# Where VectorE rescales the quantised rows in two FFN stages, and which engine normalises x

**Profiler page.** The page is one execution under the profiler, slowest core; times in us unless marked ns, Lnnn a source line. Parts: engine busy times, 40 slices in busy tenths (PEclk is TensorE's granted clock), DMA queues, the critical chain, the costliest instruction groups (busy, mean ns, idle before and its releaser), DMA issues.

```text
span 539.1 us, 9561 instructions; the slowest of 8 cores (535.7 to 539.1 us)
## 1 busy us (share of the span) xinstructions
PE 483.2 (90%) x3290; PEld 328.8 (61%) x3308; DVE 420.5 (78%) x951; ACT 256.8 (48%) x592; POOL 261.4 (48%) x397
## 2 busy tenths in 40 slices
PE   3987988889898998999999789999999988999996
PEld 3876977777876665666666645444544325666664
DVE  0899999999786989876458978996778533898965
ACT  2644466565353121225677455666567773212121
POOL 3489899999834656766753004000000120666541
PEclk9999899999999999999999999999999999999999
DMA  7940000000003000000000000000000000000000
GB/s 203 266 94 2 1 2 0 2 2 1 1 1 79 2 0 1 1 0 1 1 0 2 2 2 2 2 2 1 1 2 2 2 2 0 1 10 10 21 10 30
DMA packets 8129, 10.32 MB, mean 19 GB/s; under 512 B 969, under 2 KB 7634, under 8 KB 8018
## 3 DMA queue, kind: packets, MB, share of 16 engines
q1 hardware_dynamic: 8082, 9.71, 6.9%
HBM read 8.60 MB, written 1.05 MB: 18 GB/s over the span
## 4 chain that ended last, share of the span: by engine, by line
PE 47%; DVE 24%; POOL 16%; issue 7%; ACT 4%; DMA 0%; DVEq 0%; POOLq 0%; ACTq 0%
PE att_OT_ps L2380 6%; PE att_ST L2363 5%; PE ffn_shared_ps L778 5%; PE att_MX L1962 4%; PE ffn_up_ps L659 4%; POOL gla_kk L1352 3%; POOL gla_ks L1353 3%; DVE att_maxes L2203 3%; PE ffn_gate_ps L659 3%; POOL gla_prod L1335 3%; DVE front_xn L218 2%; PE ffn_hT_ps L744 2%; POOL att_QT L1381 2%; PE ffn_gate_ps L677 2%; DVE ffn_hq L166 2%
## 5 line engine op out<-in xcount | busy, mean ns | idle before, releaser
L2317 ACT ACTIVATE att_PT<-att_ST 128x512 f32<-128x512 f32 (+3 forms) x192 | 83.1, 494 | 31.8 <-PE att_ST L2366 23.1
L2203 DVE TENSOR_REDUCE att_maxes<-att_MX 128x1 f32<-128x512 f32 (+3 forms) x141 | 83.5, 657 | 15.2 <-PE att_MX L1965 9.2
L206 POOL TENSOR_SCALAR front_rstd<-front_mv 128x1 f32<-128x1 f32 x16 | 8.2, 511 | 136.7 <-DVE front_mv L200 136.6
L2363 PE MATMUL att_ST<-att_QT,att_KT 128*128 128x512 bf16 (+3 forms) x184 | 58.0, 326 | 3.4 <-ACT att_PT L2317 2.3
L1962 PE MATMUL att_MX<-att_KT,att_QT 128*128 128x512 bf16 (+3 forms) x167 | 50.3, 328 | 1.4 <-DVE att_maxes L2203 0.6
L778 PE MATMUL ffn_shared_ps<-wdT,ffn_hqT 128*128 128x256 f32 x192 | 48.5, 394 | 1.4 <-ACT ffn_hqT L616 0.9
L599 ACT ACTIVATE ffn_silu<-ffn_gate_ps 128x704 f32<-128x704 f32 x16 | 12.1, 757 | 65.8 <-PE ffn_gate_ps L659 60.0
L135 POOL TENSOR_TENSOR ffn_h<-ffn_h,ffn_hmagic 128x704 f32<-128x704 f32 x15 | 25.1, 1675 | 37.5 <-DVE ffn_hmagic L128 37.5
L659 PE MATMUL ffn_up_ps<-wuT,ffn_xqT 128*128 128x352 f32 x128 | 43.1, 459 | 0.0
L778 PEld LDWEIGHTS ffn_shared_ps<-wdT,ffn_hqT 128*128 128x128 f32 x192 | 33.8, 189 | 15.3 <-issue 6.4
L659 PE MATMUL ffn_gate_ps<-wgT,ffn_xqT 128*128 128x352 f32 x128 | 41.7, 469 | 1.1 <-ACT ffn_xqT L622 1.1
(11 more groups left out here) (282 smaller groups left out, 1270.6 us busy)
## 6 DMA issues: line engine op xcount, KB each, us to landing
att_KT<-const_fills SPq DMA_DIRECT2D x1, 1024.0 KB, 13.5
att_QT<-const_fills SPq DMA_DIRECT2D x1, 1024.0 KB, 8.2
out<-x_all SPq DMA_DIRECT2D x8, 128.0 KB, 1.7
x_all<-x SPq DMA_DIRECT2D x1, 768.0 KB, 9.6
att_QT<-L_ffn_w_down SPq DMA_DIRECT2D x1, 704.0 KB, 11.3
att_QT<-L_ffn_w_gate SPq DMA_DIRECT2D x1, 640.0 KB, 7.3
att_QT<-L_ffn_w_up SPq DMA_DIRECT2D x1, 640.0 KB, 8.8
gla_mask<-const_level_masks SPq DMA_DIRECT2D x1, 448.0 KB, 11.0
```

The lines of the kernel that those rows point to most:

```text
L2203: VE.tensor_reduce(unit_maxima(maxes, u), unit_part(MX[:, u % UNIT_RING, :], u), AX.X, ALU.max).then_inc(done["unit_max"], 1)
L2317: A(PT[:, m % 2, hh, cs:QHALF], ST[:, (GROUP * m + hh) % SCORE_RING, cs:QHALF], ACT.Exp, scale=SCALE_B).then_inc(done["exp"], 1)
L2363: last = mm(ST[:, n % SCORE_RING, cs:QHALF], KT[:, h, kt * P:(kt + 1) * P], QT[:, qh, h, cs:QHALF], start=True, stop=not diag)
```

**Starting point.**

| | before |
|---|---|
| median of 3 runs | 540.74 us (540.08 to 540.77) |
| the profiled execution: time, span of its slowest core | 540.88 us, 539.1 us |
| spans of the 8 cores | 535.7 to 539.1 us |
| busy, of the span: TensorE (PE) | 483.2 us, 90% |
| VectorE (DVE) | 420.5 us, 78% |
| ScalarE (ACT) | 256.8 us, 48% |
| GpSimd (POOL) | 261.4 us, 48% |
| chain that ended last, by engine | PE 47%, DVE 24%, POOL 16%, issue 7%, ACT 4% |

**Computes.**

```python
def fp4_quant_dequant(x):                   # blocks of 16 along the last dimension
    xb = x.reshape(shape[:-1] + (shape[-1] // 16, 16))
    scale = jnp.maximum(jnp.max(jnp.abs(xb), axis=-1, keepdims=True) / 6.0, 1e-12)
    xn = xb / scale
    idx = jnp.searchsorted(_MID, jnp.abs(xn))
    return (_GRID[idx] * jnp.sign(xn) * scale).reshape(shape)

def ffn(x, w_gate, w_up, w_down):           # 256 -> 704 -> 256
    gate, y = fp4_linear(x, w_gate), fp4_linear(x, w_up)
    return fp4_linear(silu(gate) * y, w_down)   # both operands through fp4_quant_dequant

x = x + gla(layernorm(x))
x = x + ffn(layernorm(x))
x = x + attention(layernorm(x))
x = x + ffn(layernorm(x))
```

**Modification.** VectorE no longer normalises x for the tiles from 2 on in the FFN stages. GpSimd makes the shift, minus mean times reciprocal deviation, behind the reciprocal deviation, and ScalarE computes x times reciprocal deviation plus shift at the head of its slot. VectorE's rescaling of h of the tile before moves from behind the fifth step (the division) to behind the first (the largest values), and its rescaling of x from there to behind the second step. Two entries of idle matmuls ahead of the turning of h are dropped in the first FFN stage (2 at slot 2, 7 at the last tile) and one in the second (2 at slot 2).

```diff
+    def minus_mean(self, pool, j):
+
+        p, done, b = j % 2, self.done, self.b
+        pool.wait_ge(done["rstd"], j + 1)
+        self.nc.gpsimd.tensor_scalar(b["shift"][:, p, :], b["mv"][:, p, 0:1], b["rstd"][:, p, :], -1.0, ALU.mult,
+                                     ALU.mult).then_inc(done["shift"], 1)
+
+    def normalise_on_scalar(self, act, j):
+
+        p, done, b = j % 2, self.done, self.b
+        act.wait_ge(done["shift"], j - self.READY + 1)
+        if j >= 2:
+            act.wait_ge(done["xq"], j - 1)
+        self.nc.scalar.activation(b["xn"][:, p, :], self.x[:, j, :], ACT.Identity, bias=b["shift"][:, p, :],
+                                  scale=b["rstd"][:, p, :]).then_inc(done["xn"], 1)
...
-    idle_before_h = {1: 11, 2: 2, tiles - 1: 7} if attention else {1: 11, 2: 2, tiles: 3}
+    idle_before_h = {1: 11} if attention else {1: 11, tiles: 3}
...
-                if ahead(t + 3):
-                    front.normalise(dve, t + 3)
                 for n in range(STAGES):
...
-                    if n == 4:
-                        if there(t - 1) and not in_parts(t) and not in_parts(t - 1):
-                            H.rescale(dve, t - 1)
-                        if ahead(t + 2):
-                            X.rescale(dve, t + 2)
+                    if n == 0 and there(t - 1) and not in_parts(t) and not in_parts(t - 1):
+                        H.rescale(dve, t - 1)
+                    if n == 1 and ahead(t + 2):
+                        X.rescale(dve, t + 2)
...
                 if ahead(t + 4):
                     front.deviation(pool, t + 4)
+                    front.minus_mean(pool, t + 4)
...
             def slot(t, p):
                 if proj and t == 2:
                     act.wait_ge(attention["cleared"], 1)
+                if ahead(t + 3):
+                    front.normalise_on_scalar(act, t + 3)
                 if there(t + 1):
```

More of the change, by code:

```diff
@@ L175 @@
 STAGES = 7
-FFN_SEMS = ("stats", "moments", "rstd", "xn", "x_amax", "x_scale", "x_recip", "x_inv", "x_normed", "x_power", "x_magic", "x_rounded", "xq", "var_eps", "x_shifted", "x", "silu", "up", "h", "h_amax", "h_scale", "h_recip", "h_inv", "h_normed", "x_turned", "h_power", "h_magic", "h_rounded", "hq", "down", "h_turned", "h_shifted", "xqT", "gate", "hqT")
+FFN_SEMS = ("shift", "stats", "moments", "rstd", "xn", "x_amax", "x_scale", "x_recip", "x_inv", "x_normed", "x_power", "x_magic", "x_rounded", "xq", "var_eps", "x_shifted", "x", "silu", "up", "h", "h_amax", "h_scale", "h_recip", "h_inv", "h_normed", "x_turned", "h_power", "h_magic", "h_rounded", "hq", "down", "h_turned", "h_shifted", "xqT", "gate", "hqT")
 class Front:
@@ L222, in front_buffers @@
 def front_buffers(sb):
-    return {"stats": sb("stats", [P, 2, 6]), "mv": sb("mv", [P, 2, 2]), "rstd": sb("rstd", [P, 2, 1]),
+    return {"stats": sb("stats", [P, 2, 6]), "mv": sb("mv", [P, 2, 2]), "rstd": sb("rstd", [P, 2, 1]), "shift": sb("shift", [P, 2, 1]),
             "xn": sb("xn", [P, 2, D]), "scale": sb("scale", [P, 2, D // FP4_BLOCK]),
```

**Effect.** Run time went up by 0.77%.

| | before | after |
|---|---|---|
| median | 540.76 us | 545.61 us |
| ratio, 95% interval | | 1.0077 (1.0055 to 1.0099) |
| spans of the 8 cores, profiled execution | 535.7 to 539.1 us | 536.8 to 543.4 us |
| time less the span of the slowest core | 1.8 us | 2.2 us |
| from the first gate matmul of the first FFN stage to the end, core 7 | 369.1 us | 369.2 us |

Slower, by 4.2 us by the ratio and 4.8 us by the medians. A few executions, whatever the kernel, are 2% to 10% longer with a low granted clock on several cores; medians and ratios here leave them out, and the profile of one kernel (only x rescaled early) is of such an execution, so its rows are from core 7, which had clock 0.990.

The account below looks back on a forecast made before the run. A loop through VectorE, GpSimd and TensorE was taken to bound the first tiles of both FFN stages. The terms gave 540.7 - 2 - 1.5 - 2 = 535.2 us; 535.5 us was predicted, range 531.5 to 540.

Parts of the forecast that it names:

- VectorE held at the normalisation of x for GpSimd: Second FFN stage: VectorE's normalisation of x, 1.83 and 1.76 us, is held by GpSimd's subtraction; ScalarE can take it.
- A loop of rounding and VectorE: Second FFN stage: rounding 3.5 us, VectorE 5.3 us plus 0.4 us; about 9.2 us a tile, 0.9 less than before.
- The prices of the loop: Second FFN stage: three tiles gain 2.7 us, less about 0.6 us for the first tile's wait for rounding: -2 us.
- 1.5 us in the first tiles of the first stage: First FFN stage: two or three tiles bound by such a loop, with more VectorE work in each: -1.5 us.
- 2 us at its last tile: First FFN stage, last tile: rescaling h early returns up to 2.6 us of TensorE's time, counted as 2.
- The dropped idle matmuls taken as free: Both FFN stages: the 11 dropped streaming matmuls stood in waits that the change shortens; no cost was counted.
- The way to the other side: VectorE waits for GpSimd in every slot, making 12 slots 0.3 us longer each: 544 us; slower had chance 0.09.

**Why the prediction was wrong.**

The kernel became 0.77% slower (545.6 against 540.8 us); 535.5 us was forecast. The main cause is in two parts. First, at full TensorE clock the change is worth nothing: from the first gate matmul of the first FFN stage to the end a core takes 369.2 us, against 369.1. ScalarE's normalisation of x alone takes the kernel before to 534.8 us, and with the early rescalings added to that it takes 542.6 us, because VectorE then waits for GpSimd's rounding in every slot (9.0 us in 6 waits in the second stage), and all that stands behind it in the slot is late. The early rescalings alone, with VectorE still normalising x, change nothing (541.8 us): VectorE then normalises x (0.99 us) while it would wait anyway, so taking that instruction away leaves only a longer wait (1.4 us instead of 0.5). Second, dropping the idle matmuls costs 3.0 us more (542.6 to 545.6 us) through TensorE's clock. After the change a core without a drop from the first FFN stage on takes 536.8 us, where the cores took 535.7 to 539.1 us before. A further 0.4 us lies outside the span of the cores, in every kernel with ScalarE's normalisation; its cause is open.

- **VectorE held at the normalisation of x for GpSimd, and ScalarE idle enough to take it: right.** The instruction takes 0.60 us on ScalarE instead of 1.8 us on VectorE, and alone it brings 1.3% (0.9872).
- **A loop of rounding and VectorE would form and take 9.2 us a tile in the second stage: right in kind, wrong in size.** It takes 9.8 us. From the start of the rescaling of h to the magic numbers it is 6.15 us, not 5.7: 0.4 us had been added for instructions held up beside GpSimd's rounding of x, and it is nearly 0.9; the rescaling itself is stretched from 0.88 to 1.39 us. From the magic numbers to the rescaling it is 3.7 us, not 3.5, since GpSimd is still busy with the shift, its third small instruction (0.75 us beside VectorE's magic numbers, where the same instruction took 0.26 us in a slot of the first stage).
- **The prices of the loop were set against the kernel before only.** Three tiles were counted as gaining 0.9 us each; from rounding to rounding they take 9.8, 9.8 and 9.2 us on core 7, against 10.1, 10.1 and 9.6, together 0.8 us less. But the tile ahead of them, where VectorE's wait for the first rounding had been put at 0.6 us, takes 9.5 us against 8.3, and the one behind them, which takes no x any more and was not counted, 8.8 against 7.9. The second stage is 0.9 us longer (76.2 against 75.3 us) instead of 2 us shorter. With the rounding of h cut to half and the rescaling still early, it is 70.8 us: GpSimd's rounding is in the loop that sets these tiles.
- **1.5 us in the first tiles of the first stage, 2 us at its last tile: wrong.** TensorE started the gate matmuls of tile 5 there 2.3 us ahead of before, and was on par again one tile later: it waited 1.0 us for the rescaling of h and 1.2 us for the addition of the down product, which now stands behind VectorE's wait. Moved ahead of the rescaling, this addition gives 538.4 instead of 545.6 us, and the first stage up to its last tile takes 67.3 instead of 70.3 us, as with the late rescalings (67.2), although VectorE idles as long as without that move: what cost there was the addition behind the wait. At the last tile the sum put 1.3 us of other matmuls ahead of the turning of h; the trace of the kernel before has 1.8 us of them (251.66 to 253.49 us). There h is now turned without a wait, 2.3 us sooner than before counted from the first gate matmul, but TensorE then waits 2.7 us for ScalarE, against 1.0, and when h of the next tile is turned 0.7 us is left.
- **The dropped idle matmuls taken as free: wrong; they were worth 3.0 us.** With TensorE idle for 2.67 us near 257 us, four of eight cores then run 3.4 us at half clock; with the idle matmuls back none does. Near 217 us three cores drop, behind 1.01 and 1.18 us of idle time, with or without the idle matmuls; with the addition moved ahead none does. From the first gate matmul of the first FFN stage to the end a core with three drops took 373.6 us and one without 369.2 us: 1.5 us for each. Of the three drops on each of the two slowest cores, the idle matmuls account for the one near 257 us; that the one near 306 us goes with them too is not explained.
- **The way to the other side was named rightly** (VectorE waiting for GpSimd in every slot, 544 us), but given 0.09. It came near in the number partly by luck: it had 0.3 us more in each of 12 slots and no part of the clock, where the schedule with the idle matmuls kept gave 542.6 us and the clock the rest. What was missing was to ask whether the half of the change that moves work earlier was needed at all: before, h had been rounded for 2 to 5 us when it was rescaled, and in the second stage TensorE waited for it 2.9 us in all.

The stretching can be followed step by step on core 4 of the changed kernel. GpSimd's addition for x starts at 493.49. The rescaling of h starts at 493.57, that addition ends at 494.21, and the rescaling ends at 494.96, 0.75 us behind that; GpSimd's subtraction, started at 494.29, ends at 495.54, 0.58 us behind the rescaling; the scales, started at 494.89, end at 495.59, just behind GpSimd. They take turns. The Trainium skill states this on the page "SBUF — State Buffer", section "SBUF: two separate sides": the pair of ports that VectorE and GpSimd share is "an exclusive lock, not a bandwidth split", also for a VectorE instruction with two SBUF inputs against a GpSimd one that reads SBUF. The trace agrees: 1.39 us beside GpSimd, 0.89 us alone.

On the clock: core 4 of the changed kernel ran from 220 to 223 us and from 261 to 264 us at a granted clock of 0.50, where core 7 had 1.00, with the same idle times ahead. The Trainium skill's page "TensorE: Matmul & The Clock Gate", section "What's actually happening", says that "the default state is throttled, and activity releases the throttle"; the trace agrees so far as the drops near 217 and 257 us follow TensorE's idle time and go when it is filled or taken away.

Left open: the drop near 306 us, in the attention stage that the change does not touch. In one profiled execution of each kernel it is (at 298 to 312 us) on 1 core before, on 4 after, on none with the idle matmuls back or with ScalarE's normalisation alone, on 2 with the early rescalings alone, on 2 with the addition first, on 1 with the rounding of h cut short and on at least 4 with only x rescaled early. TensorE's idle times ahead of it are the same before and after (1.2 and 1.3 us); why more cores drop was not tried, nor why cores with the same idle times differ. The kernel before waited 1.9 us in one piece near 209 us, and none of its cores dropped there. Also open is what the early rescaling of h costs without that of x.

**What to carry to other kernels.**

Before an instruction is moved ahead, look up when its input is ready: here one that stood 2 to 5 us behind its producer never waited, and right behind the producer it turned into a wait that everything later in the slot inherits, among it a buffer release for TensorE. Price the two halves of a change apart and together; here one alone was worth 1.3% and the other took it back. And where short waits of TensorE are moved or idle matmuls dropped in a kernel timed by its slowest of eight cores, count the clock: here idle times of 2.2 us in two pieces and of 2.7 us in one were followed, on some of the cores, by a drop that cost another 1.5 us, and the slowest core is what is timed.

**What the runs showed of the hardware that was not expected.**

A two-input VectorE instruction (128x704, float32) took 1.39 us beside a GpSimd instruction on SBUF and 0.89 us alone, and GpSimd's 128x256 subtraction 1.25 instead of 0.73 us: both lose. And the same program on eight cores has different clock drops on each of them: in one execution of the changed kernel, core 4 had three in the stages from the first FFN on and core 6 none.
